# A two-layer relational GNN on one core: where VectorE copies y of group A, and where its slot matrix is built

## The diff under test

VectorE copies y of group A directly behind send 3. The slot matrix of group A for a turn is built at the end of the turn before it (for turn 0 ahead of the loop), and the key one-hots of number 3 are built behind send 4, ahead of group A's new one-hots. At the start of layer 1 VectorE waits for its last slot matrix of layer 0.

```diff
--- before.py
+++ after.py
@@ -1208,6 +1208,8 @@
                     dve.wait_ge(s_store[0], 16 * NCH)
                     layernorm(1)
 
+                if l == 1:
+                    dve.wait_ge(s_slothot[0], dve_spans.value() + total * 2 + 2)
                 nc.vector.memset(slotv[:, :], 0.0).then_inc(s_spanstep[l], 1)
                 dve.wait_ge(s_const, 7)
                 dve.wait_ge(s_rows, 3)
@@ -1361,6 +1363,7 @@
                 for j in range(DEEP):
                     send(0, j)
                     keys_of(j)
+                first_slots(0, 0, 0, 0)
                 with dve.Fori(0, total) as q:
                     i, w = dve_turn.now()
                     spans = [load_span(dve, b, i) for b in range(2)]
@@ -1384,14 +1387,13 @@
                         build_hots(b, k)
 
                     next_send(3)
+                    take_y(q, 0)
                     next_send(4)
-                    first_slots(q, 0, i, w)
+                    next_key(3)
                     dve.wait_ge(s_hot[l], q * (2 * HOTS) + HOTS)
                     group_keys(0, ni * 2, nw)
                     dve.wait_ge(s_keyw[l], q * 2 + 3)
                     next_hots(0, 0)
-                    take_y(q, 0)
-                    next_key(3)
                     add_group(q, 0, *spans[0])
                     next_send(5)
                     next_key(4)
@@ -1424,6 +1426,7 @@
                     take_y(q, 1)
                     add_group(q, 1, *spans[1])
                     add_block(q, w, base)
+                    first_slots(q + 1, 0, ni, nw)
                     dve_turn.go()
```

## What the kernel has to compute

```python
def layer0(feat, weight, src, dst, etypes):          # 16 relations
    h_src = feat[src]
    msg = 0
    for r in range(16):
        msg = msg + (h_src * (etypes == r)[:, None]) @ weight[r]
    return segment_sum(msg, dst, 6250)

def layer1(feat, src, dst, etypes, basis, coeff, self_weight, bias):   # 32 relations
    rel_weights = einsum('rb,bio->rio', coeff, basis)
    agg = segment_sum(feat[src], dst * 32 + etypes, 6250 * 32).reshape(6250, 32, 64)
    out = einsum('nri,rio->no', agg, rel_weights)
    out = out / maximum(in_degree, 1.0)[:, None]
    return out + feat @ self_weight + bias

h = maximum(layernorm(x), 0);  x = x + layer0(h, ...)
h = maximum(layernorm(x), 0);  x = x + layer1(h, ...)
```

## The kernel as it stood

| what | value |
|---|---|
| time, median of three | 3209.22 us (3206.52 to 3215.46) |
| profiled execution, its own time | 3207.13 us |
| span of the profile | 3205.4 us |
| PE busy | 2898.1 us (90%) |
| PEld busy | 2474.4 us (77%) |
| GpSimd (POOL) busy | 2339.0 us (73%) |
| VectorE (DVE) busy | 2090.1 us (65%) |
| ScalarE (ACT) busy | 871.3 us (27%) |
| granted TensorE clock, mean | 0.96 |

### Profiler output for the unedited kernel

How to read it: one execution, slowest core, us unless ns; L and a number is a source line. 1 busy time by engine, 2 the same in 40 slices (tenths; PEclk the granted TensorE clock), 3 DMA queues, 4 the chain that set the end, 5 groups by cost and what they waited for, 6 DMA issues and landing times.

```text
span 3205.4 us, 112008 instructions
## 1 busy us (share of the span) xinstructions
PE 2898.1 (90%) x39355; PEld 2474.4 (77%) x39356; DVE 2090.1 (65%) x5790; ACT 871.3 (27%) x2138; POOL 2339.0 (73%) x2300
## 2 busy tenths in 40 slices
PE   3099999999999999999959999999999999999998
PEld 3087777777888777778758888888888888888887
DVE  8866656666666666666676666666666666666666
ACT  2022222222222222222222222222222222222222
POOL 5077777777777777777747777777777777777774
PEclk9999989999999999999969999999999999999999
DMA  4022222222222222222212222222222222222222
GB/s 124 13 62 58 58 58 58 58 59 59 63 60 58 58 58 59 58 58 59 58 59 58 57 57 58 57 57 57 57 58 57 58 57 57 55 54 56 57 57 58
DMA packets 94254, 187.17 MB, mean 58 GB/s; under 512 B 40720, under 2 KB 40726, under 8 KB 94080
## 3 DMA queue, kind: packets, MB, share of 16 engines
q0 software_dynamic: 71680, 113.68, 17.6%
q1 hardware_dynamic: 22555, 73.25, 6.9%
HBM read 179.65 MB, written 7.13 MB: 58 GB/s over the span
## 4 chain that ended last, share of the span: by engine, by line
PE 66%; DVE 9%; issue 9%; DVEq 7%; POOL 5%; DMA 3%; ACT 1%; SPq 0%; POOLq 0%; ACTq 0%
PE ps L904 23%; PE ps L920 17%; PE ps L884 10%; PE ps L872 9%; POOL gath L566 5%; PE ps L934 4%; DVEq L375 3%; DMA gath<-table,idx 2%; DVE swork L1266 2%; PE ps L894 2%; PE ps L925 1%; DVE swork L1130 1%; DVE swork L1131 1%; DVEq L357 1%; DVEq L1336 1%
## 5 line engine op out<-in xcount | busy, mean ns | idle before, releaser
L566 POOL DMA_INDIRECT gath<-table,idx x2240 | 2305.6, 1029 | 814.9 <-issue 657.7
L1266 DVE TENSOR_TENSOR swork<-swork,iotaT 128x768 bf16<-128x768 bf16 (+2 forms) x1804 | 852.7, 522 | 429.3 <-PE ps L904 233.3
L904 PE MATMUL ps<-h,swork 128*128 128x192 bf16 x9968 | 993.9, 250 | 1.1 <-DVE swork L1266 1.1
L904 PEld LDWEIGHTS ps<-h,swork 128*128 128x128 bf16 x9968 | 816.1, 99 | 95.3 <-issue 75.8
L920 PE MATMUL ps<-skeyhot,swork 128*64 128x288 bf16 x8064 | 655.4, 291 | 12.1 <-issue 11.8
L732 ACT ACTIVATE swork<-ps 128x192 bf16<-128x192 f32 x896 | 296.0, 330 | 1345.2 <-PE ps L904 1336.8
L884 PE MATMUL ps<-W,agg 65*80 65x65 f32 (+1 forms) x7168 | 562.5, 237 | 4.0
L872 PE MATMUL ps<-onehot,gath 128*64 128x128 bf16 (+1 forms) x10080 | 475.9, 229 | 97.0 <-DMA gath<-table,idx 59.3
L884 PEld LDWEIGHTS ps<-W,agg 65*80 65x80 f32 (+1 forms) x7168 | 534.9, 153 | 19.9 <-issue 10.1
L872 PEld LDWEIGHTS ps<-onehot,gath 128*64 128x64 bf16 (+1 forms) x10080 | 437.3, 117 | 134.9 <-issue 111.5
L722 ACT ACTIVATE agg<-ps 128x384 f32<-128x384 f32 (+3 forms) x672 | 334.4, 524 | 686.2 <-PE ps L872 456.4
(11 more groups left out here) (178 smaller groups left out, 901.9 us busy)
## 6 DMA issues: line engine op xcount, KB each, us to landing
swork<-sorted_src SPq DMA_DIRECT2D x114, 512.0 KB
gath<-table,idx POOLq DMA_INDIRECT x2240, 2.5
table<-h SPq DMA_DIRECT2D x10, 495.0 KB, 4.0
out_x<-h SPq DMA_DIRECT2D x5, 280.0 KB
xs<-in_x SPq DMA_DIRECT2D x1, 960.0 KB
onehot<-in_src SPq DMA_DIRECT2D x2, 275.0 KB
agg<-in_dst SPq DMA_DIRECT2D x2, 275.0 KB
onehot<-in_edge_type SPq DMA_DIRECT2D x2, 275.0 KB
```

Source lines behind the costliest of these rows:

```text
L566: nc.gpsimd.indirect_dma_start(out=gath[:, b, c, 0:3 * DP], out_offset=None, in_=table[l], in_offset=bass.IndirectOffsetOnAxis(ap=idx[:, b ...
L904: last = nc.tensor.matmul(ps_pick[j % 2], sends[:, j % DEEP, t - c0, :], h3[:, t, :, 0:D], start=(t == c0), stop=(t == c1 - 1))
L1266: piece = nc.vector.tensor_tensor(sends[:, j % DEEP, t0 - c0:t1 - c0, :].rearrange("p t (k e) -> p t k e", e=8), offset[:, j * P:(j + 1) * ...
```

## A guess before measuring

TensorE was taken to set layer 1's pace, with GpSimd's unresting gathers limiting the gain; 60% of at most 55 us, 33 us, was taken off in layer 1 and nothing in layer 0, giving 3176 us, range 3150 to 3211.

## Measured

About level: a run takes 0.41% less time than it did.

| kernel | time, median | range |
|---|---|---|
| before | 3206.26 us (6 runs) | 3203.79 to 3215.46 |
| changed | 3193.59 us (6 runs) | 3189.29 to 3201.98 |

The ratio is 0.9959, 95% interval 0.9945 to 0.9973: 13 us are won, and 33 us were forecast. The profiled execution of the changed kernel took 3201.98 us, the longest of its six, so the two profiles differ by 5.2 us only (spans 3205.4 and 3200.2 us). What the profile says of the 13 us therefore holds for 5 of them; the rest was won in executions that were not profiled.

What follows compares the result with a forecast made beforehand.

Steps and rivals of the forecast that it cites:

- The wait for y goes completely: Layer 1, TensorE's once-a-turn wait for group A's copy of y: claimed to vanish, at most 55 us to win.
- Send 3 is pushed back by about 0.5 us: VectorE: the slot matrix built at the turn's end may delay send 3 by about 0.5 us, ending near 2520.8.
- Layer 0 does not change: Layer 0: expected unchanged, since GpSimd's gathers there follow one another without rest, 99.8 us of 100.
- 60% of the 55 us, 33 us, remain: Layer 1: gathers partly shrink with the shorter turn, so 33 us of at most 55 us are won.
- The strongest way to the other side: Layer 1: gathers keep their length, TensorE waits, its clock falls, time near 3222 us; slower by over 0.3% given 0.08.

## Review

### Why the prediction was wrong: the gathers hardly got shorter with the turn

**The wait for y goes completely: right.** In layer 1 TensorE waited once a turn for VectorE's copy of the relations' result, y, and the scatter behind it started 0.2 us late; 56 turns of this are 55 us. The wait was to end because the copy would follow send 3 and end over 1 us before it is needed. In the changed kernel the copy ended 1.6 us ahead of the slot matmul, and neither the wait for y (41.3 us in 52 turns before) nor the late start behind it (9.9 us) is left.

**Send 3 is pushed back by about 0.5 us: right, and harmless.** From the addition of the block to send 3 it took 3.36 us before and 3.94 us after, 0.58 us more.

**Layer 0 does not change: right.** 26.13 and 26.12 us a turn. GpSimd went from gather to gather there in both kernels.

**60% of the 55 us, 33 us, remain: wrong.** This is the step that failed: 13 us arrived, under a quarter. The prediction saw that GpSimd never rests, worked out 27.0 us for 20 gathers at the length that they had in layer 1 and 25.9 us at the length that they had in layer 0, and then guessed that the length would move towards the lower figure as the turn got shorter. In the profiled executions it hardly did: the mean gather was 1.047 us before and 1.041 us after, so 20 of them with their gaps take 26.9 us, and the turn is 26.95 us. TensorE now waits for gathered rows, 50.4 us, where it had waited for y. The bound was in the prediction's own numbers: 20 x (1.048 + 0.30) = 26.96 us for 20 gathers against a turn of 27.05 us leaves 5 us over 56 turns, which is what the two profiles differ by and nearer to the 13 us than 33. The lower figure was also too low: 0.995 us a gather is one stretch of 100 us, and over all of layer 0 the mean is 1.004 us, which makes 26.2 us for 20 and not 25.9.

**The strongest way to the other side: true but for the clock.** Gathers that keep their length, and TensorE waiting for them in layer 1, came in the main as this rival had them. It also had the clock fall there and the time rise to 3222 us, a figure for which it gave no working. The granted clock stayed at 1.00 (the higher level, 2.4 GHz) in layer 1, though TensorE waited for rows for about 1 us once a turn, and the time fell.

**The main cause of the measured outcome.** Of 55 us, 13 arrived, because in layer 1 GpSimd had almost no time to spare. Three runs show it. With 19 gathers instead of 20 in a turn of layer 1, the kernel before took nearly the same time (ratio 0.9989), with the wait for y unchanged; GpSimd then paused 1.81 us a turn, from which at most about 0.17 us a turn of room follows for 20 gathers, some 9 us in all, by an estimate that counts the missing gather at the mean length. With the same gather left out, the changed kernel fell to 0.9860 of the time before, where the change alone gives 0.9959. And with all 20 gathers in place, but VectorE's four key one-hots of a turn cut from 128x1280 to 128x256, the changed kernel fell to 0.9830, 55 us: the mean gather went from 1.041 to 1.002 us. So gathers take as long as VectorE's work beside them lets them, and moving VectorE's instructions about does not take that work away. Short one-hots in the kernel before were not tried, so a share of the 55 us may be VectorE's own shorter work.

The Trainium skill states, in "SBUF — State Buffer", section "Who interferes with whom", that a VectorE instruction with two SBUF inputs contends with a GpSimd instruction that reads SBUF. The one-hots have two SBUF inputs and the gather reads its indices from SBUF, and the trace agrees: the gather beside two of them took 1.49 us against 0.94 us behind them, and 0.96 us beside the short ones. Beside a TENSOR_SCALAR of 128x1152, which reads one large input, it took 0.95 us. The same section tells of a probe in which a `tensor_tensor` did not stall a transfer, and infers the reason: it takes only the shared read interface, and building descriptors needs the write interface. Here the gather's own instruction became longer; whether the reading of its indices was held up or the building of its descriptors, no run separates.

**Which part of the change does the work.** The copy alone, moved behind send 3, gave nothing (ratio 1.0005): in its profile, of an execution 5.5 us above the median, layer 1 gained as with the whole change (26.93 us a turn), and layer 0 lost 13 us. With the slot matrix built between send 3 and the copy it was 1.0017, so a late slot matrix was not what cost layer 0. Only with the key one-hots directly behind send 4 did the gain appear, 0.9949, and this without a slot matrix at the end of the turn before. These two ran on different chips, and their medians, 3211.63 and 3201.71 us, are 10 us apart where the ratios say 22. The gathers of layer 0 had a mean of 1.004 us before, 1.005 us with the whole change, 1.015 us with slot matrix and copy moved, and 1.010 us with the key one-hots moved too. They go with the turn (26.13, 26.12, 26.32 and 26.24 us), but why the key one-hots help was not isolated: it may be that they part send 4 from group A's one-hots, so that a gather gets through between them. That is argued and not shown, and the longest gathers do not speak for it: over 1.6 us took 29 of 1065 in layer 0 with the key one-hots moved and 11 of 1060 without.

What stays open is the part of the 13 us that lies outside the profiled execution, which shows 5.2 us. In the faster executions the gathers may have shrunk more.

### What to carry to other kernels

When a wait on the engine that sets the pace is to be taken away, first ask how much the next engine has to spare. An engine that shows only its fixed gap between instructions may have very little to give, even at a busy share of 77%: (busy time + count x gap) per turn is its turn, and what a shorter wait elsewhere can win ends near there, unless the instructions themselves get shorter. Leaving out one unit of that engine's work, in the kernel before and in the changed one, is a cheap way to see whose turn it was.

Where two engines hinder each other, the order of the instructions on one of them is a cost on the other, and a piece moved for its own sake (here the copy) can be paid for in a stage that has nothing to do with it.

### What the runs showed of the hardware

- A gather on GpSimd (one index a partition, 128 rows) took 0.94 us with nothing beside it and 1.49 us beside two of VectorE's one-hots; its end then came 0.08 us behind theirs. Beside a longer run of VectorE's instructions it took up to 2.0 us in layer 1 and 2.2 us in layer 0.
- With 19 gathers instead of 20 the changed kernel's gathers grew from 1.041 to 1.081 us in the mean, and over half of what was taken out came back: a gather with its gap is 1.041 + 0.305 = 1.35 us less work, the turn fell from 26.95 to 26.34 us, 0.61 us, so 0.74 us was given back.
- In the kernel before, GpSimd showed no pause in layer 1 although TensorE set the turn; a pause appeared only with one gather left out. A missing pause did not prove that GpSimd was the limit. At most about 0.17 us a turn of room was left by the estimate above, and the gathers' lengths filled the turn.
